# First attention of a two-layer vision tower as one pipeline over three groups, with spare products in TensorE's waits

**Profiler page.** One profiled execution on the slowest core, in us unless ns is written; L12 is line 12 of the kernel. 1 busy time (PEld: TensorE's weight loads), 2 busy tenths in 40 slices (PEclk: granted clock), 3 DMA queues, 4 the chain that ended last, 5 costly groups with the idle time before them and its releaser, 6 DMA issues.

```text
span 590.6 us, 11869 instructions
## 1 busy us (share of the span) xinstructions
PE 448.2 (76%) x4720; PEld 320.1 (54%) x4720; DVE 396.8 (67%) x1001; ACT 213.3 (36%) x437; POOL 45.8 (8%) x85
## 2 busy tenths in 40 slices
PE   4968165347875885949999778978674789999996
PEld 2545154234761222949755334555453667699996
DVE  0357856578675997474645899899999954514484
ACT  0225921225437442440344334424213364044520
POOL 0001011100300000002100000000100230010012
PEclk9999655558896997979999999989877699999999
DMA  8995000000003000000300000000000061000001
GB/s 299 432 362 117 1 0 0 2 1 0 2 2 108 0 1 0 3 0 1 143 4 1 1 1 3 1 3 3 2 2 2 2 214 74 1 1 1 2 1 41
DMA packets 5159, 27.05 MB, mean 46 GB/s; under 512 B 753, under 2 KB 3057, under 8 KB 4209
## 3 DMA queue, kind: packets, MB, share of 16 engines
q1 hardware_dynamic: 5104, 26.30, 12.6%
HBM read 25.70 MB, written 0.59 MB: 45 GB/s over the span
## 4 chain that ended last, share of the span: by engine, by line
PE 46%; DVE 36%; issue 9%; ACT 4%; POOL 2%; DMA 1%; DVEq 1%; ACTq 0%; POOLq 0%; SPq 0%
PE ps L582 6%; PE ps L946 5%; PE ps L568 5%; DVE regA L1666 4%; DVE lower L1743 4%; PE ps L371 4%; DVE k L1741 4%; PE ps L689 4%; PE ps L690 3%; PE ps L605 2%; DVE regA L1614 2%; PE ps L958 2%; DVE regA L1648 2%; POOL rstd L1299 2%; DVE tsum L1423 1%
## 5 line engine op out<-in xcount | busy, mean ns | idle before, releaser
L1666 DVE SCALAR_TENSOR_TENSOR regA<-ps,regW 128x384 f32<-128x384 f32 x96 | 49.0, 551 | 15.7 <-ACT regW L1129 14.8
L689 PE MATMUL ps<-regW 128*128 128x384 f32 x96 | 42.5, 524 | 16.7 <-DVE regA L1666 14.4
L1129 ACT ACTIVATE regW<-ps 128x384 f32<-128x384 f32 x48 | 23.6, 492 | 73.7 <-PE ps L690 73.7
L1648 DVE COPY_PREDICATED regA<-masks,ps 128x768 f32<-128x768 uint8 x45 | 40.5, 1028 | 0.2 <-DVE ball L1635 0.2
L605 PE MATMUL ps<-ball,regW 128*128 x256 | 33.7, 297 | 9.0 <-DVE ball L1652 6.0
L690 PE MATMUL ps<-regW 128*128 128x384 f32 x96 | 39.5, 494 | 0.0
L605 PEld LDWEIGHTS ps<-ball,regW 128*128 128x128 f32 x256 | 32.6, 211 | 10.2 <-issue 10.2
L636 PE MATMUL ps<-ohs,regA 128*128 128x384 bf16 x96 | 25.5, 350 | 14.7 <-ACT ball L1100 9.8
L1087 ACT ACTIVATE ball<-ps 128x128 f32 x80 | 22.2, 278 | 38.6 <-PE ps L605 19.7
L568 PE MATMUL ps<-ball 128*128 128x384 bf16 x162 | 29.3, 338 | 4.9 <-DVE ball L1520 4.9
L1888 DVE TENSOR_TENSOR regA<-ps,regA 128x512 f32<-128x512 f32 x16 | 11.1, 692 | 31.9 <-ACT regA L1259 31.9
(11 more groups left out here) (295 smaller groups left out, 904.2 us busy)
## 6 DMA issues: line engine op xcount, KB each, us to landing
regW<-in_w SPq DMA_DIRECT2D x3, 2048.0 KB, 8.7
regW<-in_wd SPq DMA_DIRECT2D x1, 4096.0 KB, 20.8
regW<-in_wu SPq DMA_DIRECT2D x1, 4096.0 KB, 26.6
regA<-in_patches SPq DMA_DIRECT2D x2, 1296.0 KB, 10.2
regA<-in_tab SPq DMA_DIRECT2D x2, 1024.0 KB, 16.5
regW<-in_qkw SPq DMA_DIRECT2D x1, 1544.0 KB, 6.1
regA<-in_patches SPq DMA_DIRECT2D x1, 972.0 KB, 15.1
cst<-in_consts SPq DMA_DIRECT2D x1, 941.5 KB, 9.7
```

The lines of the kernel that those rows point to most:

```text
L689: nc.tensor.matmul(unit_at(n, 0, 384), w[:, HD + 1:TURNS], x, start=True, stop=True)
L1648: post(nc.vector.copy_predicated(dst, m[:, c * 384:(c + 1) * 384].unsqueeze(1).to_broadcast([128, 2, 384]), src), "tab_used")
L1666: ins = nc.vector.scalar_tensor_tensor(featT[:, r % 6, low, :, 0 if side else 33:32 if side else 65], unit_at(n, 1, 384).rearrange("p (c t ...
```

**Timings so far.**

| | before |
|---|---|
| time, median of 3 | 594.56 us (592.28 to 596.97) |
| the profiled execution | 592.46 us, span 590.6 us |
| TensorE products busy | 448.2 us (76% of the span), 4720 instructions |
| VectorE busy | 396.8 us (67%), 1001 instructions |
| ScalarE busy | 213.3 us (36%) |
| GpSimd busy | 45.8 us (8%) |
| granted TensorE clock, mean of the span | 0.88 |

**Computes.**

```python
tok = concatenate([main, xl, xr, yu, yd], -1)          # patch projections, 768 inputs each
x = layernorm(tok) * ln_g + ln_b
key_phase = tanh(gelu(x @ ke_w1 + ke_b1) @ ke_w2 + ke_b2) * pi
query_phase = tanh(gelu(x @ qe_w1 + qe_b1) @ qe_w2 + qe_b2) * pi
amp = softplus(x @ amp_w + amp_b) + 0.1
V = x @ v_w + v_b
kr, ki, qr, qi = amp * cos(key_phase), amp * sin(key_phase), amp * cos(query_phase), amp * sin(query_phase)
retrieved = causal sums over tokens of (kr*qr + ki*qi) V / sqrt(position * 64)
x = x + layernorm(retrieved) @ out_w + out_b
# first feed-forward: 64 experts, one per token, chosen by signs
xn = layernorm(x)
tile_sigs = sign(Wd.mean(axis=1))                      # the tile sums; cluster_sigs from them
tidx = argmax over clusters, then over the 8 tiles of the best one, of sign(xn) @ sigs.T
```

**Patch.** The tokens' weights and the patches of the first group are loaded in four chunks, each with a semaphore of its own, and most constants behind the patches. TensorE's, ScalarE's and VectorE's programs of the first attention are put into another order, in which each norm is cut in two (statistics and scaling) with other groups' work between; the sums over the weights of the 64 experts are cut into five pieces, one of 32 experts and four of 8. The negated absolute value for softplus and the holding of the phases are done by VectorE in groups, and the sine function is called once ahead of its use on a small operand. Spare products, with a result that nothing reads, are put ahead of some of TensorE's waits. The ranking takes 18 products where it took 45 in the first routing (10 in the second), and the permutation matrices have four buffers where they had two; in both sorts the lowest parts of the first two tiles are multiplied later. The core of the diff:

```diff
 TILES4 = [(0, 4), (4, 8), (8, 11)]
+FIRST_CHUNKS = [(0, 1), (1, 2), (2, 4), (4, 6)]
...
         parts = [B[0][:, 0:N // 2].bitcast(BF16), B[0][:, N // 2:N].bitcast(BF16), B[5][:, 0:N // 2].bitcast(BF16)]
-        perms = [B[1][:, 0:N // 2].bitcast(BF16), B[2][:, 0:N // 2].bitcast(BF16)]
+        perms = [B[i][:, a:a + N // 2].bitcast(BF16) for a in (0, N // 2) for i in (1, 2)]
...
-            load(tokw[:], A["tokw"], "in_tok")
-            for g, (a, b) in enumerate(TILES4):
+            for i, (k, m) in enumerate(FIRST_CHUNKS):
+                load(tokw[:, k * 256:m * 256], A["tokw"][:, k * 256:m * 256], f"in_tok{i}")
+                load(patches[:, k:m, 0:TILES4[0][1] * PI], A["patches"][:, k:m, 0:TILES4[0][1] * PI], f"in_tok{i}")
+                if i == 1:
+                    load(cols[:], A["cols"], "in_first")
+                    load(cst[:, 0:128], A["consts"][:, 0:128], "in_first")
+            load(rows[:], A["rows"].partition_broadcast(128), "in_rows")
+            for g in (1, 2):
+                a, b = TILES4[g]
                 load(patches[:, :, a * PI:b * PI], A["patches"][:, :, a * PI:b * PI], f"in_patches{g}")
-                if g == 0:
-                    load(rows[:], A["rows"].partition_broadcast(128), "in_const")
-                    load(cst[:], A["consts"], "in_const")
-                    load(cols[:], A["cols"], "in_const")
-                    load(scale_row[:], A["scale"].partition_broadcast(128), "in_const")
             load(attw[:], A["attw"], "in_att")
+            load(cst[:, 128:], A["consts"][:, 128:], "in_const")
+            load(scale_row[:], A["scale"].partition_broadcast(128), "in_const")
...
+            def keep_busy(what, g, n):
+                o = job(what, g)
+                for _ in range(n):
+                    nc.tensor.matmul(ps[:, o:o + 512], oneb[:], zb[:], start=True, stop=True)
...
+            def tokenize_first():
+                w = TILES4[0][1] * PI
+                for i, (k0, k1) in enumerate(FIRST_CHUNKS):
+                    pe.wait_ge(S[f"in_tok{i}"], 32)
+                    for far in range(2):
+                        for k in range(k0, k1):
+                            last = nc.tensor.matmul(ps[:, far * 512:far * 512 + w],
+                                                    tokw[:, k * 256 + far * 128:k * 256 + far * 128 + 128],
+                                                    patches[:, k, 0:w], start=(k == 0), stop=(k == KC - 1))
+                        if k1 == KC:
+                            post(last, "tok_ps")
...
             def score(g):
+                if g == 0:
+                    pe.wait_ge(S["consts_made"], 2)
+                    keep_busy("score", 0, 44)
                 pe.wait_ge(S["kq_ready"], g + 1)
                 rows_of("score", g, tile_of(B[3]), tile_of(B[4]))
...
             def out_layer(g):
+                keep_busy("rnT", g, (5, 6, 5)[g])
                 pe.wait_ge(S["retr_ready"], g + 1)
                 tiles_T("rnT", g, HB, PI, TILES4, PI)
+                keep_busy("att", g, 2)
                 wait_used(pe, JOB["rnT", g])
                 rows_of("att", g, tile_of(B[1]), lambda t: att_w(6))
             score(0)
+            score(1)
             retrieve(0)
-            score(1)
+            score(2)
             retrieve(1)
+            retrieve(2)
             out_layer(0)
-            score(2)
-            retrieve(2)
             out_layer(1)
             out_layer(2)
             for g in range(3):
+                keep_busy("h1T", g, (0, 10, 14)[g])
                 pe.wait_ge(S["h1_ready"], g + 1)
                 tiles_T("h1T", g, HA, PI, TILES4, PI)
+            keep_busy("h1B", 0, 2)
             wait_used(pe, JOB["h1T", 2])
             for g in range(3):
                 tiles_T("h1B", g, B[0][:, 0:N].rearrange("p (t n) -> p t n", n=128), 128, TILES9, 128)
...
             for g in range(3):
+                keep_busy("z1T", g, (16, 10, 2)[g])
                 pe.wait_ge(S["z1_ready"], g + 1)
                 tiles_T("z1T", g, HA, 128, TILES9, 128)
...
+            def spare_products(n):
+                for _ in range(n):
+                    nc.tensor.matmul(ps[:, 3584:4096], oneb[:], zb[:], start=True, stop=True)
             def route_and_sort(E, r, dup, meanwhile=lambda: None):
+                if r == 0:
+                    spare_products(14)
                 pe.wait_ge(S["oh_ready"], r + 1)
-                for j in range(NT):
-                    for i in range(j + 1):
-                        nc.tensor.matmul(ps[:, j * E:(j + 1) * E], trib[:] if i == j else oneb[:], oh[:, i, 0, 0:E],
-                                         start=(i == 0), stop=(i == j))
+                split = min(NT, 512 // E)
+                parts_of = [(a, b) for a, b in ((1, split), (split, NT)) if a < b]
+                nc.tensor.matmul(ps[:, 0:E], trib[:], oh[:, 0, 0, 0:E], start=True, stop=True)
+                for a, b in parts_of:
+                    nc.tensor.matmul(ps[:, a * E:b * E], trib[:], oh[:, a:b, 0, 0:E], start=True, stop=False)
+                for i in reversed(range(NT - 1)):
+                    for a, b in parts_of:
+                        a = max(a, i + 1)
+                        if a < b:
+                            nc.tensor.matmul(ps[:, a * E:b * E], oneb[:], oh[:, i, 0:1, 0:E].to_broadcast([128, b - a, E]),
+                                             start=False, stop=(i == 0))
...
-                    for i, part in enumerate(parts):
+                    pieces = [(j, 0), (j, 1), (j, 2)]
+                    if j < 2:
+                        pieces = [(0, 0), (0, 1)] if j == 0 else [(1, 0), (1, 1), (0, 2), (1, 2)]
+                    for t, i in pieces:
+                        if (t, i) == (0, 2):
+                            pe.wait_ge(S["parts_low"], r + 1)
                         for g in range(3):
-                            last = nc.tensor.matmul(ps[:, 1536 + g * 512:1536 + g * 512 + 384], part[:, j * 128:(j + 1) * 128],
-                                                    perms[j % 2][:, g * 384:(g + 1) * 384],
-                                                    start=(j == 0 and i == 0), stop=(j == NT - 1 and i == 2))
-                    post(last, "perm_used")
+                            last = nc.tensor.matmul(ps[:, 1536 + g * 512:1536 + g * 512 + 384], parts[i][:, t * 128:(t + 1) * 128],
+                                                    perms[t % 4][:, g * 384:(g + 1) * 384],
+                                                    start=(t == 0 and i == 0), stop=(t == NT - 1 and i == 2))
+                        if i == 2:
+                            post(last, "perm_used")
...
-            route_and_sort(E0, 0, 2)
+            route_and_sort(E0, 0, 2, lambda: spare_products(17))
...
+            act.wait_ge(S["in_const"], 32)
+            act.wait_ge(S["minus_abs"], 3)
+            done(act, nc.scalar.activation(B[0][:], B[0][:], ACT.Exp), "z_exp")
             post(nc.scalar.activation(B[0][:], B[0][:], ACT.Ln, bias=C["one"]), "ln_ready")
-            for what, dst, bias in (("w2k", B[3], "ke_b2"), ("w2q", B[4], "qe_b2")):
-                for g in range(3):
+            for g in range(3):
+                for what, dst, bias in (("w2k", B[3], "ke_b2"), ("w2q", B[4], "qe_b2")):
                     columns(what, g, dst, ACT.Tanh, bias=Cc[bias])
-            wait_used(act, JOB["w2q", 2])
-            for i in range(2):
-                done(act, nc.scalar.activation(B[3 + i][0:64, 0:NI], B[3 + i][0:64, 0:NI], ACT.Abs), "phase_abs")
-            act.wait_ge(S["phase_held"], 2)
-            for a, b in TILES4:
+            nc.scalar.activation(table_seen[:, 1:2], C["one"], ACT.Sin, bias=C["sin_bias"], scale=C["sin_scale"])
+            for g, (a, b) in enumerate(TILES4):
                 for i in range(2):
+                    act.wait_ge(S["phase_held"], 2 * g + i + 1)
                     v = B[3 + i][:, a * PI:b * PI]
                     post(nc.scalar.activation(v, v, ACT.Sin, bias=C["sin_bias"], scale=C["sin_scale"]), "sines")
...
+            def tile_sums(a, b):
+                if a == 0:
+                    dve.wait_ge(S["in_wd"], 16)
+                last = nc.vector.tensor_reduce(tsum[:, a:b], wd[:, a * 128:b * 128].rearrange("p (t h) -> p t h", h=128), X, ALU.add)
+                if b == E0:
+                    step(last)
+            def minus_abs(g):
+                a, b = TILES4[g]
+                z = B[5][:, a * PI:b * PI]
+                wait_used(dve, JOB["amp", g])
+                post(nc.vector.scalar_tensor_tensor(B[0][:, a * PI:b * PI], z, -1.0, z, ALU.mult, ALU.min), "minus_abs")
...
+            amplitudes_values(0)
+            amplitudes_values(1)
+            minus_abs(0)
+            minus_abs(1)
+            amplitudes_values(2)
+            minus_abs(2)
+            dve.wait_ge(S["in_const"], 32)
+            nc.vector.tensor_copy(trib[:], C["triS"]).then_inc(S["consts_made"], 1)
+            tile_sums(0, 32)
```

(173 more changed lines are left out.)

17 lines of the change are left out of this document (8 added, 9 removed).

**Forecast.** Through about 152 us the prediction took a chain hopping between engines, not one engine's work, as the bound. Its terms 7 + 4 + 11 + 3 + 1 = 26 us led from 594.6 to about 568 us, range 556 to 582.

**After the run.** New time over old: 0.9637, so faster.

| | before | changed |
|---|---|---|
| time, median | 594.42 us (592.28 to 596.97) | 572.66 us (571.18 to 575.29) |
| ratio | 1 | 0.9637 (0.9584 to 0.9690) |
| the profiled execution | 592.46 us, span 590.6 us | 572.11 us, span 570.2 us |
| TensorE products busy | 448.2 us | 469.9 us |
| VectorE busy | 396.8 us | 401.4 us |

The account below looks back on a forecast made before the run.

Parts of the forecast that it names:

- The prediction's sum of 26 us: Whole kernel: gains of 7 + 4 + 11 + 3 + 1 = 26 us, from 594.6 to about 568 us.
- They waited for loads: Tokenizing products at the front: the first 36 waited for loads; with chunked loads they should end some 7 us sooner.
- 4 us from the tile sums: After the tokenizing products: half the 8.61 us reduction moved later, an absolute-value pass moved, sine table preloaded; about 4 us.
- 11 us from 75 to 120 us: From 75 to 120 us: new order hides GpSimd's round trip, spare products lift the clock, halving TensorE's links; 11 us less.
- 3 us in the first sort: First sort: a warm clock, four permutation buffers instead of two and fewer ranking products are worth 3 us.
- 1 us in the second: Second sort: a gain of 1 us, named beside the first sort's 3 us.
- The way to slower: TensorE's order: 151 spare products at clock 0.50 cost an extra 33 us, ending near 602 us; chance of slower 0.04.

**Why the prediction came out right, and which of its steps did not.**

The prediction said 568 us, from 556 to 582, and the kernel takes 572.66. The main cause of the gain is the order of the programs, above all in the attention: with that stretch alone put back into the old order the kernel took 582.48 us, and its length from the first score product to the last norm went from 28.53 to 37.60 us. Part of that loss is spare products that fit only the new order: with no spare product in either kernel, the old order of that stretch took 583.42 us and the new one 577.45, so the order alone is worth 6.0 us there. What the order did is seen in the chain of waits of that stretch. Before, VectorE waited in it for 5.7 us of products; in the changed kernel it waits for 1.0, as the other products run beside its work on other groups. The spare products came second: without them, with TensorE's clock at 0.73 from 60 to 75 us and 0.50 behind, the new order took 577.45 us in place of 572.66. The prediction's sum of 26 us stands against 20.4 us between the two profiled spans, and its terms came out as follows.

- **"They waited for loads", so the tokens' products end some 7 us sooner.** This step failed, though the 7 us came. It took the difference between 14.87 us for the first 36 products and 10.89 for the last 36 for waiting, at 0.30 us a product. But 24 of the last 36 products have 324 columns and all of the first have 432. The weight loads in the trace of before follow each other without a gap, 0.72 us apart up to 11.65 us and 0.36 apart from 12.10 us on:

```profile
L371 PE MATMUL ps<-regA,tokw x72: 436/526/1060, 8.6 to 34.5; 128*128 128x432 f32 x48, 128*128 128x324 f32 x24
...
10.93 0.34 PEld L371 LDWEIGHTS ps<-regA,tokw 128*128 128x128 f32 x1 [0.38 <-issue]
11.65 0.28 PEld L371 LDWEIGHTS ps<-regA,tokw 128*128 128x128 f32 x1 [0.38 <-issue]
12.10 0.19 PEld L371 LDWEIGHTS ps<-regA,tokw 128*128 128x128 f32 x1 [0.17 <-issue]
12.47 0.19 PEld L371 LDWEIGHTS ps<-regA,tokw 128*128 128x128 f32 x1 [0.17 <-issue]
```

  So there was no wait beyond the start at 8.64 us; the first few products ran at half rate, and the rest were wider than the later ones. With the loads in chunks the products begin 4.4 us sooner and end only 1.1 us sooner. The stage gained 6.9 us all the same by the last value of the attention (54.93 to 48.02 us): with the old loads put back it was 51.41 us, so the loads make 3.4 us. The other 3.5, the rest by difference, are put down to the order of the programs, with statistics, transposes and products of different groups interleaved; no run put that order back alone. That the sum's 7 us was met is luck.
- **4 us from the tile sums (VectorE's reduction of the experts' weights, half of it moved to later gaps), the phases and the sine table.** The direction was right, the size was not: from the last value to the first score product the kernel went from 16.78 to 14.61 us, 2.2. Cutting the reduction is what carries it: with it put back in one piece this stage takes 17.75 us (47.67 to 65.42), longer than before. ScalarE reaches its first sine 3.2 us sooner after the last value (14.70 to 11.48 us), but VectorE now holds the phases in twelve operations from 55.62 to 61.45 us, ahead of the first keys, and gives back 1 us.
- **11 us from 75 to 120 us, by other groups' work under GpSimd's round trip and by a warm clock that halves TensorE's links.** It measured 8.9: 8.1 in the attention and 0.8 in the norms behind it. The clock did rise (0.89 to 1.00 in place of 0.50), but little hung on it: without the spare products the attention stretch took 2.0 us more, all in its first 24 products, and the norms behind it 1.0. From the first retrieved values to the last norm it took 25.57 us with the spare products and without; there VectorE sets the pace. GpSimd's round trip is only in part hidden by other groups' work. Of its six powers in that stretch, one of 1.0 us still stands on the chain, and four have a piece of the tile sums in their place, 4.5 us in all, where the chain of before held 5.8 us of GpSimd. These waits were not shortened but filled: with the tile sums in one piece, GpSimd stands on the chain there again.
- **3 us in the first sort and 1 us in the second.** The first sort gained 1.3 us: the first 27 products did go from 6.03 to 4.55 us, but the chain then turned to VectorE, which makes the matrices, works on the spline table between them and for 1.8 us on the experts' tiles, so four buffers could not run further ahead than VectorE fills them. The fewer ranking products brought 0.1 us (from the keys to the positions 9.77 us in place of 9.88): they are done at 110.73 us, and VectorE turns to their result only at 111.94, behind work of its own. The 17 spare products ahead of the sort took 5.19 us, 0.31 each, at a clock of 0.73, and the first permutation product began at 118.00 us, 1.0 us after its matrix was done (116.98). All that follows the first sort, the second sort within it, gained 1.0 us; it was not taken apart, so the 1 us of the second sort is neither shown nor refuted.
- **The way to slower, spare products at the lower clock on the chain.** It did not happen, as the 44 ahead of the first score took 9.66 us, 0.22 each, at full clock, and ended 1.9 us before the keys were ready. The mechanism is real, though: with the attention in the old order, the spare products were 14.0% of the chain of waits from 62 to 100 us, and taking them out of that kernel changed its time by only 0.9 us (582.48 with, 583.42 without).

The Trainium skill says in "TensorE: Matmul & The Clock Gate" (section "Wait — 56ns, not 53.3ns?") that products of 512 columns start 426.7 ns apart at 1.2 GHz and 215.7 ns apart at 2.4 GHz. The trace agrees at both levels: the 44 products took 9.66 us at a clock of 1.00, 0.22 each, and with the old order four spare products at a clock of 0.50 started 0.43 us apart, from 73.09 to 74.37 us.

What stays open: the overlap of intervals leaves the worth of the spare products (4.8 us), of the loads (2.4 us) and of the cut reduction (2.8 us) loose by some microseconds in the total time; the marks in the traces place them. The share of the front's order, 3.5 us, is a difference and was not tested by itself.

**What to carry to other kernels.**

Where several groups pass through a chain that hops between engines, first interleave the groups until one engine works without waiting; then see what a warm TensorE is still worth, and here it was about a fifth of the gain. Waits that remain can be filled with work that does not depend on the groups, as the four pieces of the tile sums, which cost 0.5 us at most. Spare products are counted for one order of the work: in another order the same counts land on the path and pay for themselves at best. Before a product's mean time is taken for a wait, compare products of one shape, and look at whether the weight loads follow each other without a gap.

**What the runs showed of the hardware that was not expected.**

- A change of ScalarE's table cost 1.28 us and no more in these rows. In the changed kernel's timeline, the next operation begins 0.02 us after the load:

```profile
51.00 1.28 ACT L1080 ACT_TABLE_LOAD   x1
52.30 1.28 ACT L1080 ACTIVATE ball<-ball,cst 128x1188 f32<-128x1188 f32 x1
53.60 1.28 ACT L1054 ACT_TABLE_LOAD   x1
54.90 3.00 ACT L1054 ACTIVATE ball<-ps,cols 128x432 f32<-128x432 f32 x6
```

  The Trainium skill, in "ScalarE: Activation LUTs" (section "What ACT_TABLE_LOAD costs"), gives about 1.28 us for the load and agrees there; it adds a drain of about 1.38 us to each change, of which this trace shows nothing, since the operation before ended at 50.98 us, 0.02 us ahead of the load. Here the measurement decides.
- The clock does not stay up because spare products stand in the program: with the old order and the same 151 products it was 0.79 and 0.75 from 60 to 90 us, with TensorE idle in between for up to 5.1 us ahead of a product with masked scores, and there four spare products took 1.91 us from 73.09 us on, at a clock of 0.50 from 73 to 75 us.
